# Routing of tokens to experts worked out pair by pair inside the mixing loop, in one graph layer on one core

## The chip, the cores and the metric

The program runs on one core of one Trainium2 chip. The metric is the device time of one execution in microseconds (us). The kernel before took 1790.4 us (median of 3 runs, 1788.32 to 1790.41). All times below are in us from the start of the span of one profiled execution, unless they are marked ns.

## The reference: what is computed

The input is `x`, 1250 tokens of 1024 values (padded to 1280, that is 10 tiles of 128), and 20000 edges. The layer is

```python
xn = _layernorm(x)
x = x + gnn(xn, edges, W, b) + mix(xn, W_q, W_k, W_v, W_o)     # graph aggregation + linear attention
x = x + ffn(_layernorm(x), ...)                                 # 8 experts, 4 per token, plus a shared expert

logits = h @ router_w;  scores = softmax(logits);  top_i = top_k(scores + bias, 4)
w = scores[top_i] / sum(scores[top_i])
routed = sum over the 4 chosen experts of w * down_e(silu(gate_e(h)) * up_e(h))       # 1024 -> 512 -> 1024
shared = s_down(silu(s_gate(h)) * s_up(h))                                            # 1024 -> 256 -> 1024
```

The kernel computes each expert only for the tokens that chose it. So it must turn the choices into lists: for every expert the numbers of its tokens in order, cut into tiles of 128 rows, and a weight for each entry.

## The kernel before, in words

Every matmul of full precision is made of three fast ones (`mm3`, L113): each operand is split into a high and a low part, the high part by a copy on ACT (ScalarE), the low part by a subtraction on DVE (VectorE). The program is a row of phases. Each phase has its own semaphores. At its end all engines meet, the POOL engine (GpSimd) clears the semaphores one by one (`clear`, L48, the instruction at L53), and all engines meet again (L49) before the next phase starts. The leave-taking of the phase itself is recorded under L43.

- `features_and_aggregate` (L874) ends with the graph aggregation for 10 tiles. SP (the engine that here only issues transfers) stores each finished tile to the scratch tensor `x1` in device memory (L956), and at the end waits until the stores have landed (L960 and L961).
- `mix_share_and_route` (L1100) is the phase that the change rewrites. A loop over tiles t = 0 to 9 gives PE (TensorE) this order of work (L1593 to L1606): the first half of the mixing product `mix(t, 0)` (24 matmuls), `turn(t - 1)` (8 transposes of the normalised tile before), `down(s - 1)` and `gate_up(s)` of the shared expert for s = t - 3 while s is below `NT - KEPT` = 5, `mix(t, 1)`, the router's logits `route(t - 1)`, and `turn_a(s)`. DVE and ACT have orders of their own, written out by hand, that serve these steps (L1275, L1368). For DVE it is `add_mix(t, 0)` (add and statistics), `turned_low(t - 1)`, `add_down(s - 1)`, `activate(s)`, `add_mix(t, 1)`, `norm_stats(t)`, `take_logits(t - 1)`, `a_low(s)`.
- Behind the loop comes the tail. PE does the shared expert for the last `KEPT` = 5 tiles (s = 5 to 9, L1607 to L1647). Between these, DVE does the routing of all 10 tiles at once: softmax, rank of each expert by comparison of all pairs, selection, counts by two small matmuls (L1618, L1619), positions, then `slots_of(c)` for 8 chunks of 5 entries (L1484): a one-hot row of list columns (`slot_one`), a one-hot row of lanes (`lane_hot`), and with POOL (L1237) the products with token number and weight. `list_rows(c)` on PE (L1621) multiplies them and adds all up in one bank of the accumulator memory. Six last DVE instructions (L1510 to L1515) turn the sum into `to_rows`, `from_rows` and `row_weights`; the last releases `lists_done`. POOL waits for that, copies the first column of row numbers and gathers the first 128 rows (L1239 to L1244). SP stores the last five output tiles (L1212) and waits for them (L1213).
- `experts` (L1656) walks through the tiles of the lists in order, expert by expert (`by_expert`, L1683). There are 43 of them here. Per tile PE does `gate_up`, `turn_x` of the next tile, `down` of the tile before and `turn_a`; POOL gathers the rows of a coming tile and scatters the result of an earlier one with an adding transfer. The column of the lists that a tile uses is simply its running number g.

In the accumulator memory the logits, the counts and the lists share the bank `plog`. ACT must load a table (ACT_TABLE_LOAD) whenever it changes between square root, silu and exponential.

Of the kernel before, what the change touches and what calls it, by code (L numbers as in the profile page):

```python
# [6 lines left out]
F32 = mybir.dt.float32  # L7
# [866 lines left out]
def features_and_aggregate(nc, io, scr):  # L874

    with Phase(nc) as ctx:
# [21 lines left out]
        x1_in, x1_out = [sem(f"p4_x1_in{b}") for b in range(2)], [sem(f"p4_x1_out{b}") for b in range(2)]  # L898
# [6 lines left out]
        def _(sp):  # L905
# [41 lines left out]
            for t in range(NT):  # L947
# [8 lines left out]
                sp.dma_start(scr["x1"][t, :, :], x1[:, t % 2, :]).then_inc(x1_out[t % 2], 16)  # L956
                if t + 2 < NT:
                    sp.wait_ge(x1_out[t % 2], 16 * (t // 2) + 16)
                    load_x(t + 2)
            for b in range(2):  # L960
                sp.wait_ge(x1_out[b], 8 * NT)  # L961

# [131 lines left out]
RING = 5  # L1094
KEPT = 5
LAG = 3
CHUNK = 5


def mix_share_and_route(nc, io, scr, out):  # L1100

    with Phase(nc) as ctx:
        sb = lambda n, s, d=F32: ctx.enter_context(nc.sbuf_tensor(n, s, d))
        home = lambda tensor: nc.lookup_mloc(tensor).addr
        ps = lambda n, s: ctx.enter_context(nc.psum_tensor(n, s, F32))
        sem = ctx.sem
        G = 2 * SHARED
        arena, used = home(scr["matrix_lo"]), [16 * 1024]

        def small_tile(name, shape, d=F32):  # L1110

            size = -(-4 * math.prod(shape[1:]) // 32) * 32
            used[0] += size
            assert used[0] <= 32 * 1024
            return nc.alloc_sbuf_tensor_at(name, shape, d, offset=arena + used[0] - size)

        m_hi, m_lo = scr["matrix_hi"], scr["matrix_lo"]
        xT_hi, xT_lo = scr["xT_hi_ring"], scr["xT_lo_ring"]
        x1, xn = sb("p5_x1", [T, RING, D]), scr["rows"]
# [16 lines left out]
        pcount = plog[:, 256:256 + 2 * NT * EXPERTS].rearrange("p (k w) -> p k w", k=2)  # L1136
        plist = plog[:, 0:3 * SLOTS]

        r_in = sem("p5_r_in")
        xT_in, x1_in = [sem(f"p5_xT_in{b}") for b in range(2)], [sem(f"p5_x1_in{b}") for b in range(RING)]  # L1140
        x1_more, y_last = [sem(f"p5_x1_more{b}") for b in range(NT - RING)], sem("p5_y_last")
# [7 lines left out]
        y_mm, y_done, y_out = sem("p6_y_mm"), sem("p6_y_done"), [sem(f"p6_y_out{b}") for b in range(RING)]  # L1149
        consts, link_step, bias_in, exp_in, exp_done = sem("r_consts"), sem("r_step"), sem("r_bias_in"), sem("r_exp_in"), sem("r_exp_done")  # L1150
        sel_ready, counted, count_taken = sem("r_sel_ready"), sem("r_counted"), sem("r_count_taken")
        lane_done, slot_found, slot_two_done, slot_third_done = sem("r_lane_done"), sem("r_slot_found"), sem("r_slot_two_done"), sem("r_slot_third_done")
        listed, lists_done, from_set = sem("r_listed"), sem("r_lists_done"), sem("r_from_set")
        half = lambda h: slice(h * HALF, (h + 1) * HALF)
        tok = lambda c: slice(c * T, (c + 1) * T)
        y_dram = out.rearrange("(t p) d -> t p d", p=T)

        W = NT * EXPERTS
        lanes_i, lanes = small_tile("r_lanes_i", [T, P], I32), small_tile("r_lanes", [T, P])
        sc, ez = small_tile("r_scores", [T, NT, EXPERTS]), small_tile("r_exp", [T, NT, EXPERTS])  # L1160
        row_max, row_sum = small_tile("r_max", [T, NT]), small_tile("r_sum", [T, NT])
        bias, absent = small_tile("r_bias", [T, 1]), small_tile("r_absent", [T, NT])
        tri_i, tri = small_tile("r_tri_i", [T, EXPERTS, EXPERTS], I32), small_tile("r_tri", [T, EXPERTS, EXPERTS])
        full_i, full = small_tile("r_full_i", [T, EXPERTS, NT], I32), small_tile("r_full", [T, EXPERTS, NT])
        kth_i, kth = small_tile("r_kth_i", [T, TOP, EXPERTS], I32), small_tile("r_kth", [T, TOP, EXPERTS])
        below_i, below = small_tile("r_below_i", [T, T], I32), small_tile("r_below", [T, T], BF16)
        all_ones = small_tile("r_ones", [T, T], BF16)
        gt, eq = small_tile("r_gt", [T, NT, EXPERTS * EXPERTS]), small_tile("r_eq", [T, NT, EXPERTS * EXPERTS])
        rank, sel, sel_b = small_tile("r_rank", [T, NT, EXPERTS]), small_tile("r_sel", [T, NT, EXPERTS]), small_tile("r_sel_b", [T, NT, EXPERTS], BF16)
        wts, pos = small_tile("r_wts", [T, NT, EXPERTS]), small_tile("r_pos", [T, NT, EXPERTS])  # L1170
        before, within = small_tile("r_before", [T, NT + 1, EXPERTS]), small_tile("r_within", [T, 2, W])
        over, tiles, base = small_tile("r_over", [T, EXPERTS, NT]), small_tile("r_tiles", [T, EXPERTS + 1]), small_tile("r_base", [T, EXPERTS])
        span = small_tile("r_span", [T, EXPERTS, EXPERTS])
        row_of, row_i = small_tile("r_row", [T, TOP, NT]), small_tile("r_row_i", [T, TOP, NT], I32)
        slot_i, slot_of, lane_of = small_tile("r_slot_i", [T, TOP, NT], I32), small_tile("r_slot", [T, TOP, NT]), small_tile("r_lane", [T, TOP, NT])
        token_i = small_tile("r_token_i", [T, NT], I32)

        entry = small_tile("r_entry", [T, 3, TOP * NT])
        entry_hi = small_tile("r_entry_hi", [T, TOP * NT], F32R)
        token = small_tile("r_token", [T, NT])  # L1180
        is_kth, picked = gt[:, :, 0:TOP * EXPERTS], eq[:, :, 0:TOP * EXPERTS]
# [7 lines left out]
        def _(sp):  # L1189
            for t in range(2):  # L1190
                load_piece(sp, x1[:, t, :], scr["x1"], t, x1_in[t])
# [814 lines left out]
```

## Time and profile before

| what | value |
|---|---|
| median of 3 runs | 1790.4 us |
| the profiled execution, its own time | 1789.38 us |
| its span in the trace | 1787.5 us |
| PE busy | 1650.4 us (92% of the span) |
| DVE, ACT, POOL busy | 40%, 23%, 15% |
| mean granted clock of PE | 0.967 of full speed |
| bytes moved by transfers | 210.94 MB, 118 GB/s in the mean |

The span is the time between the first and the last instruction of the trace; the execution's own time is 1.9 us longer. PE is busy nearly all the time, so what counts is the time in which it idles or runs at a lower clock, and which wait ends last there. In rows of instructions, "[idle before <-releaser]" tells how long the engine idled ahead of the instruction and what let it go on. The end of a matmul is modelled, so busy times of PE overlap a little. An engine's name with a q (PEldq, SPq, POOLq) is that engine's sequencer, and PEld is the loading of weights into PE.

### The profile page before, as it was taken

What the parts mean: (1) busy time and instruction counts of PE and PEld (TensorE: products, weight loads), DVE (VectorE), ACT (ScalarE), POOL (GpSimd) and SP (SyncE); (2) the same over time, 40 slices, a digit from 0 to 9 for tenths busy, and PEclk for the clock granted to TensorE, in tenths of its full rate; (3) what the DMA queues carried; (4) which work ended last, traced back from release to release, by engine and by line L of the source; (5) the groups of instructions that cost most, each with busy time, mean ns of one, the idle gap of its engine ahead of it and who ended that gap; (6) DMA issues with size and microseconds to landing.
All of it is one profiled execution on the core that took longest, in us unless ns stands there. A gap on an engine that the chain in (4) does not pass through costs nothing. (4 is left out here: it accounts for less than half of the span.)

```text
span 1787.5 us, 23519 instructions
## 1 busy us (share of the span) xinstructions
PE 1650.4 (92%) x7839; PEld 1322.9 (74%) x7840; DVE 710.3 (40%) x1351; ACT 414.2 (23%) x736; POOL 263.2 (15%) x453
## 2 busy tenths in 40 slices
PE   6999868999699998999987699999999999999996
PEld 5878745665388786787775588888888888888885
DVE  8431287665423222433456423333151515142421
ACT  3231141111211200121110323232141414141411
POOL 3212121110000000000003022212121212122221
PEclk9999989999799999899998799999999999999998
DMA  7411032221534653522340524344353636353222
GB/s 291 156 36 36 24 122 77 77 76 48 202 115 153 248 190 139 202 109 104 118 175 36 189 59 145 103 145 112 59 190 59 199 59 195 59 153 94 59 53 58
DMA packets 77892, 210.94 MB, mean 118 GB/s; under 512 B 7032, under 2 KB 30328, under 8 KB 77840
## 3 DMA queue, kind: packets, MB, share of 16 engines
q1 hardware_dynamic: 63696, 160.88, 25.2%
q0 software_dynamic: 14144, 49.36, 12.3%
q8 instruction: 34, 0.56, 0.1%
q14 instruction: 18, 0.15, 0.0%
HBM read 152.76 MB, written 59.51 MB: 119 GB/s over the span
## 5 line engine op out<-in xcount | busy, mean ns | idle before, releaser
L1829 DVE TENSOR_TENSOR p_a<-p_sg,p_u 128x512 f32<-128x512 f32 x43 | 29.6, 688 | 341.8 <-PE p_u L117 341.8
L115 PE MATMUL p_y<-p_d_hi,p_aT_lo 128*128 128x512 f32 x364 | 148.7, 408 | 9.6 <-DVE p_aT_lo L1360 8.2
L115 PE MATMUL p_g<-p_gu_hi,p_xT_lo 128*128 128x512 f32 x344 | 139.7, 406 | 5.3 <-DVE p_gu_lo L1813 4.0
L117 PE MATMUL p_y<-p_d_hi,p_aT_hi 128*128 128x512 f32 x364 | 144.4, 397 | 0.0
L116 PE MATMUL p_y<-p_d_lo,p_aT_hi 128*128 128x512 f32 x364 | 143.2, 393 | 0.0
L116 PE MATMUL p_g<-p_gu_lo,p_xT_hi 128*128 128x512 f32 x344 | 135.2, 393 | 0.0
L117 PE MATMUL p_g<-p_gu_hi,p_xT_hi 128*128 128x512 f32 x344 | 135.2, 393 | 0.0
L117 PE MATMUL p_u<-p_gu_hi,p_xT_hi 128*128 128x512 f32 x344 | 133.9, 389 | 0.0
L115 PE MATMUL p_u<-p_gu_hi,p_xT_lo 128*128 128x512 f32 x344 | 133.9, 389 | 0.0
L116 PE MATMUL p_u<-p_gu_lo,p_xT_hi 128*128 128x512 f32 x344 | 133.9, 389 | 0.0
L79 POOL TENSOR_TENSOR spare<-spare 1x1 f32<-1x1 f32 x213 | 40.1, 188 | 563.1 <-DVE p_y L1834 224.1
L77 ACT COPY spare<-spare 1x1 f32<-1x1 f32 x120 | 22.6, 188 | 375.7 <-PE p_g L117 163.3
L838 PE MATMUL p_acc<-p_row,p_col 128*128 x528 | 103.7, 349 | 5.8 <-issue 3.7
L1768 ACT CAST p_xT_hi<-p_xT 128x512 fp32r<-128x512 f32 x88 | 47.4, 590 | 247.4 <-PE p_xT L1870 247.4
L785 DVE TENSOR_SCALAR p_row<-p_nodes,p_src 128x1280 f16 x176 | 97.8, 556 | 0.0
L1834 DVE TENSOR_SCALAR p_y<-p_y,row_weights 128x512 f32<-128x512 f32 x43 | 32.2, 750 | 162.6 <-PE p_y L117 155.1
L838 PEld LDWEIGHTS p_acc<-p_row,p_col 128*128 x528 | 51.9, 98 | 56.4 <-issue 20.1
L115 PEld LDWEIGHTS p_y<-p_d_hi,p_aT_lo 128*128 128x128 f32 x364 | 69.0, 190 | 23.5 <-DVE p_aT_lo L1360 9.3
L115 PEld LDWEIGHTS p_g<-p_gu_hi,p_xT_lo 128*128 128x128 f32 x344 | 65.2, 189 | 22.5 <-DVE p_gu_lo L1813 5.2
L117 PEld LDWEIGHTS p_y<-p_d_hi,p_aT_hi 128*128 128x128 f32 x364 | 69.2, 190 | 15.6
L116 PEld LDWEIGHTS p_y<-p_d_lo,p_aT_hi 128*128 128x128 f32 x364 | 69.4, 191 | 13.1
L115 PE MATMUL p_h<-matrix_hi,xT_lo_ring 128*128 128x512 f32 x160 | 65.1, 407 | 14.7 <-DMA xT_lo_ring<-xT_lo 14.7
(328 smaller groups left out, 3464.4 us busy)
## 6 DMA issues: line engine op xcount, KB each, us to landing
gu_raw<-in_gate_up SPq DMA_DIRECT2D x64, 512.0 KB, 6.1
d_raw<-in_down SPq DMA_DIRECT2D x32, 512.0 KB, 6.5
p_x<-in_x SPq DMA_DIRECT2D x20, 512.0 KB, 5.3
xT_hi_ring<-xT_hi SPq DMA_DIRECT2D x20, 512.0 KB, 4.4
xT_lo_ring<-xT_lo SPq DMA_DIRECT2D x20, 512.0 KB, 5.9
AT_hi<-p_hi SPq DMA_DIRECT2D x10, 640.0 KB, 3.7
p_deg_at<-AT_hi SPq DMA_DIRECT2D x10, 640.0 KB, 3.9
p_at_hi<-AT_hi SPq DMA_DIRECT2D x10, 640.0 KB, 4.7
```

Source lines behind the costliest of these rows:

```text
L77: return self.nc.scalar.copy(at, zero)
L79: return self.nc.gpsimd.tensor_tensor(at, zero, zero, ALU.add)
L115: pe.matmul(out, lhs_lo, rhs_hi, start=start, stop=False)
L116: pe.matmul(out, lhs_hi, rhs_lo, start=False, stop=False)
L117: return pe.matmul(out, lhs_hi, rhs_hi, start=False, stop=stop)
L785: i = nc.vector.tensor_scalar(one(row, at, j), nodes[:, :], src2[:, bass.ds(p, 1), j], None, ALU.is_equal)
L838: m = pe.matmul(acc[b][k][0:T, 0:z - a], one(col, at, j), one(row, at, j)[:, a:z], start=False, stop=False)
L1768: nc.scalar.copy(xT_hi[:, h * HALF:(h + 1) * HALF], pxT[h][:, :]).then_inc(xT_hi_done, 1)
L1829: nc.vector.tensor_tensor(a[:, :], sg[:, :], pu[:, :], ALU.mult).then_inc(a_done, 1)
L1834: nc.vector.tensor_scalar(y[:, HALF:D], py[1][:, :], scr["row_weights"][:, bass.ds(g, 1)], None, ALU.mult).then_inc(y_dve, 1)
```

## The change

- Routing is done per pair of tiles, inside the loop: `shift_logits`, `choose`, `shares`, `places`, `entries` for pair q, and `one_hots`, `weigh_slots`, `list_rows`, `take_list` for each tile u = t - 4. The last pair (8, 9) and the lists of tiles 6 to 9 are left for the tail. The running counts are carried from pair to pair in `before`.
- The place of an entry in the lists no longer depends on the counts of the other experts: expert e owns the columns 10e to 10e + 9 (`REGION` = 80 columns in place of 64). A small table `slot_of` maps the running number of a tile to its column; the last phase reads it into a register for each gather and scatter on POOL, and computes the column from e on the other engines.
- Each tile's list product (4 matmuls of 240 columns) is closed at once and added to `lists` on DVE (`take_list`), in place of 40 matmuls of 192 columns kept in one open sum.
- The products with token number and weight go from POOL and DVE to ACT: 12 activations of 128x80 per tile (`weigh_slots`).
- `KEPT` goes from 5 to 4: the shared expert of tile 5 moves from the tail into the loop. The ring of turned tiles (`RING`) is 4, the ring of `x1` stays 5 (`XRING`).
- The tail has a new order on all three engines. POOL's constants are made at the start of the phase. The exponential table is loaded five times in place of once, and the spare square root stands in every tile of the loop.
- The waits for the stores of `x1` leave the end of `features_and_aggregate` and stand ahead of the loads that read them. The wait for the last output stores leaves the end of the phase and stands in `experts`, ahead of ACT's `split_d(0)` and POOL's first scatter.

```diff
@@ features_and_aggregate, sync
-                sp.dma_start(scr["x1"][t, :, :], x1[:, t % 2, :]).then_inc(x1_out[t % 2], 16)
+                sp.dma_start(scr["x1"][t, :, :], x1[:, t % 2, :]).then_inc(x1_out[t], 16)
...
-            for b in range(2):
-                sp.wait_ge(x1_out[b], 8 * NT)
-
@@ mix_share_and_route
-RING = 5
-KEPT = 5
+RING = 4
+XRING = 5
+KEPT = 4
 LAG = 3
-CHUNK = 5
+REGION = EXPERTS * NT
...
+            def weigh_slots(u):
+                b = buffer(u)
+                act.wait_ge(entry_ready, u // 2 + 1)
+                act.wait_ge(slot_found, u + 1)
+                for i in range(TOP):
+                    for k in range(3):
+                        z = nc.scalar.activation(slot_hot[b][:, i, k, :], slot_one[b][:, i, :], ACT.Copy, scale=entry[:, k, i, u % 2:u % 2 + 1])
+                z.then_inc(slot_done, 1)
...
             for t in range(NT):
-                s = t - LAG
+                s, u = t - LAG, t - 4
+                if t >= 3 and t % 2:
+                    choose((t - 3) // 2)
+                if t >= 4 and t % 2 == 0:
+                    entries((t - 4) // 2)
+                if u >= 0:
+                    one_hots(u)
                 add_mix(t, 0)
                 if t:
                     turned_low(t - 1)
-                if 0 < s <= NT - KEPT:
+                if 0 < s <= first:
                     add_down(s - 1)
-                if 0 <= s < NT - KEPT:
+                if t >= 3 and t % 2:
+                    shares()
+                    places((t - 3) // 2)
+                if 0 <= s < first:
                     activate(s)
+                if u >= 0:
+                    take_list(u)
                 i = add_mix(t, 1)
-                norm_stats(t, i)
+                normalise(t, i)
                 if t:
                     take_logits(t - 1)
...
+                if t >= 2 and t % 2 == 0:
+                    shift_logits(t // 2 - 1)
...
+            take_list(first)
             a_low(first + 1)
...
+            one_hots(first + 1)
+            shares()
+            activate(first + 2)
+            places(4)
             add_down(first + 1)
...
             a_low(first + 2)
+            entries(4)
+            one_hots(first + 2)
+            take_list(first + 1)
+            one_hots(first + 3)
+            tile_counts()
+            activate(first + 3)
+            take_list(first + 2)
             add_down(first + 2)
...
             a_low(first + 3)
+            take_list(first + 3)
+            dve.wait_ge(list_taken, NT)
@@ tensor
             for t in range(NT):
-                s = t - LAG
+                s, u = t - LAG, t - 4
                 mix(t, 0)
                 if t:
                     turn(t - 1)
+                if t >= 3 and t % 2:
+                    count((t - 3) // 2, t - 1, max(u, 0))
...
+                if u >= 0:
+                    list_rows(u, t - 1, (t - 1) // 2)
                 mix(t, 1)
...
             gate_up(first)
             turn(NT - 1)
             turn_a(first)
+            gate_up(first + 1)
+            route(NT - 1, 4, first)
             down(first)
...
+            list_rows(first, NT, 4)
             turn_a(first + 1)
+            gate_up(first + 2)
+            count(4, NT, first + 1)
             down(first + 1)
...
             turn_a(first + 2)
+            list_rows(first + 1, NT, 5)
+            gate_up(first + 3)
+            list_rows(first + 2, NT, 5)
             down(first + 2)
...
             turn_a(first + 3)
+            list_rows(first + 3, NT, 5)
             down(first + 3)
@@ experts
+            def slot_of(g):
+                return pool.value_load(scr["slot_of"][0:1, bass.ds(g, 1)], min_val=0, max_val=REGION - 1)
+
             def gather(g):
+                slot = slot_of(g)
                 pool.wait_ge(x_in, 16 * g)
                 hold(carrier, xT_mm, 2 * g)
-                nc.gpsimd.tensor_copy(from_cell[:, :], scr["from_rows"][:, bass.ds(g, 1)]).then_inc(from_set, 1)
+                nc.gpsimd.tensor_copy(from_cell[:, :], scr["from_rows"][:, bass.ds(slot, 1)]).then_inc(from_set, 1)
```

`choose(q)` is 11 DVE instructions (12 for the last pair), `shares` 5, `places` 10, `entries` 8, `one_hots` 2, `take_list` 1, and `tile_counts` 14. `shift_logits` is 2 and is followed by one activation on ACT.

## Rows read from the trace of the kernel before

**Rows 1.** Windows: length; busy PE, PEld, DVE, ACT, POOL; PEclk; DMA share; GB/s.

```profile
714.30:902.70 188.40, 183.59 (x871) 150.14 (x872) 73.87 (x166) 34.78 (x63) 6.53 (x11) 0.97 0.35 129
902.70:985.10 82.40, 62.50 (x273) 49.63 (x271) 53.07 (x130) 9.09 (x17) 14.77 (x14) 0.87 0.29 110
985.10:995.60 10.50, 0.03 (x1) 0.06 (x1) 0.00 (x0) 0.00 (x0) 1.22 (x2) 0.50 0.25 87
995.60:1787.50 791.90, 769.62 (x3620) 635.68 (x3620) 254.39 (x313) 228.08 (x399) 168.72 (x387) 0.99 0.41 111
```

**Rows 2.** Waits of PE from 700 to 1012: total us, times, longest.

```profile
PE p_aT L1576 <- DVE p_a L1356: 7.9, 4, 3.8
PE p_mix L115 <- PEq L49: 6.0, 1, 6.0
PE p_T L115 <- DVE p_nT_lo L1344: 3.2, 5, 0.9
```

**Rows 3.** End of the aggregation, by line (durations in ns, first and last start).

```profile
L956 SPq DMA_DIRECT2D x<-p_x x1: 327/327/327, 709.2 to 709.2; - x1
...
L961 SPq EVENT_SEMAPHORE  x1: 17/17/17, 711.8 to 711.8; - x1
...
L53 POOLq EVENT_SEMAPHORE_RANGE_CLEAR  x28: 37/38/38, 712.2 to 713.9; - x28
```

**Rows 4.** DVE in order of time, from tile t = 7 of the loop to t = 8.

```profile
875.10 0.41 DVE L1360 TENSOR_TENSOR p_aT_lo<-p_aT,p_aT_hi 128x256 fp32r<-128x256 f32 x1
879.02 0.69 DVE L1320 TENSOR_TENSOR p_x<-p_x,p_mix 128x512 f32<-128x512 f32 x1 [3.51 <-PE p_mix L117]
```

**Rows 5.** The same stretch, ACT.

```profile
865.82 1.28 ACT L1274 ACT_TABLE_LOAD   x1
867.11 0.20 ACT L1274 ACTIVATE spare<-spare 1x1 f32<-1x1 f32 x1
```

**Rows 6.** DVE in the tail, in order of time.

```profile
921.01 0.83 DVE L1424 TENSOR_TENSOR r_gt<-r_scores 128x640 f32<-128x640 f32 x1
...
933.93 1.99 DVE L1446 TENSOR_TENSOR r_before<-r_before,r_within 128x8 f32<-128x8 f32 x10
...
984.83 0.22 DVE L1515 TENSOR_TENSOR row_weights<-r_gt,p_log 128x64 f32<-128x64 f32 x1
```

**Rows 7.** ACT in the tail, an activation of 128x80.

```profile
918.84 0.27 ACT L1295 ACTIVATE r_exp<-r_scores 128x80 f32<-128x80 f32 x1 [5.43 <-DVE r_scores L1412]
```

**Rows 8.** PE in order of time: two matmuls in a row, last list product, next phase.

```profile
908.43 0.40 PE L117 MATMUL p_gu<-p_gu_hi,p_nT_hi 128*128 128x512 f32 x1
...
908.66 0.40 PE L115 MATMUL p_gu<-p_gu_hi,p_nT_lo 128*128 128x512 f32 x1
...
982.86 0.78 PE L1629 MATMUL p_log<-r_slot_hot,r_lane_hot 128*128 128x192 f32 x5 [2.32 <-DVE r_slot_hot L1492]
995.57 1.94 PE L1870 MATMUL p_xT<-ident,rows 128*128 128x128 f32 x8 [11.93 <-PEq L49]
```

**Rows 9.** Short stretches around idle times of PE, columns as in rows 1.

```profile
739.00:741.30 2.30, 0.76 (x4) 0.28 (x2) 2.27 (x5) 0.00 (x0) 0.00 (x0) 1.00 0.11 30
742.60:749.00 6.40, 6.40 (x19) 5.25 (x19) 2.17 (x9) 0.20 (x1) 0.00 (x0) 0.50 0.41 168
912.00:913.10 1.10, 0.05 (x1) 0.05 (x1) 1.10 (x5) 1.08 (x2) 0.00 (x0) 1.00 0.85 346
913.10:918.00 4.90, 4.90 (x30) 4.33 (x31) 1.13 (x11) 0.31 (x1) 0.00 (x0) 1.00 1.02 418
924.00:926.30 2.30, 0.03 (x1) 0.03 (x1) 2.16 (x7) 0.00 (x0) 0.00 (x0) 1.00 1.02 410
927.00:934.00 7.00, 6.12 (x16) 4.57 (x17) 1.16 (x5) 0.12 (x1) 0.00 (x0) 0.53 0.02 6
```

**Rows 10.** End of the phase, POOL's sequencer, by line (durations in ns).

```profile
L43 POOLq DRAIN  x1: 4910/4910/4910, 985.7 to 985.7; - x1
```

**Rows 11.** Change of expert near 1300: the load of a register on PE.

```profile
L1691 PEldq TENSOR_LOAD <-tiles x1: 298/298/298, 1298.5 to 1298.5; - x1
```

## What I expected before the run

> **What bounds the kernel now.** I read the stages first [rows 1], then the waits of PE [rows 2], then the stages that the change touches in order of time. PE is the engine that sets the time: it is busy for 183.6 of the 188.4 us of the mixing loop, and for 769.6 of 791.9 us in the experts. Two stretches are different. In the tail behind the loop PE is busy for 62.5 of 82.4 us, at a mean clock of 0.87, and DVE, with 53.1 us, has nearly as much to do. Then follow 10.5 us in which PE does nothing. The waits say why the tail is long: PE's transposes of the activation wait four times, 7.9 us in all, for DVE [rows 2], since DVE is in the middle of routing steps, and at the very end PE idles 2.3 us for the last one-hot products ahead of the last list product [rows 8]. So the tail is bound by DVE and PE taking turns. That is what the change attacks.
>
> **Part 1, the waits for stores.** SP issues the last store at 709.2 and leaves the aggregation when it has landed, at 711.8; 28 semaphores are then cleared from 712.2 to 713.9 and PE starts at 714.3 after 6.0 us idle [rows 2, 3]. Without the wait the phase can close when that store is issued, at about 709.5. That is 2.3 us sooner, and two semaphores fewer at 0.065 us each (1.7 us over 27 steps) make **-2.5 us**. The stores have all landed long before the loads that now wait for them, but for the last one, which is loaded at the end of the loop. Bounds: 0 if something else closes the phase late, -3.
>
> The other moved wait, for the output stores, gains nothing: the phase ends when POOL has drained its gather, which takes 4.9 us from 985.7 [rows 10], and the stores have landed before that. ACT now waits for them ahead of its `split_d(0)`, some 9 us into the experts. They are issued some 8 us before the experts start. I count 0.
>
> **Part 2, what the loop takes on.** Two matmuls of 512 columns follow each other in 0.23 us at full clock [rows 8]. So `gate_up` (24) costs PE 5.6 us and `down` (12) 2.8 us.
> - The shared expert of tile 5 moves in: 5.6 + 2.8 + 0.2 for `turn_a`, and 0.6 for the usual wait of `down`'s second half for `nT_lo` (3.2 us over 5 tiles [rows 2]): +9.2.
> - Six list products of 4 matmuls. Five of 192 columns take 0.78 us [rows 8], so four of 240 about 0.55: +3.3. The counts are two small matmuls, hidden where PE waits anyway: +0.1.
> - DVE. A small instruction costs 0.20 us (1.99 for 10), one of 640 elements 0.83 [rows 6], so I price 0.2 us and 1.0 ns per element. `choose` is then 2.8 us, `shares` 1.1, `places` 2.2, `entries` 1.7, `one_hots` 1.2, `take_list` 0.4. That is about 11.5 us for a pair of tiles. Ten tiles take 188.4 us, a pair some 38, and DVE was busy for 73.9 of the 188.4 [rows 1]. As a load it fits. What counts is the place. In tile 7 DVE is done with `a_low` at 875.5 and its next work comes at 879.0 [rows 4], so 3.5 us are free. On even tiles `entries` and `one_hots` (2.9 us) fit in. On odd tiles `shift_logits` (0.4), the exponential on ACT (0.3 [rows 7]), `choose` and `one_hots` make 4.7 us, so `add_mix` starts 1.2 us late, and `turned_low` behind it. The second half of `down` waits just for that. Tiles 5, 7 and 9 have a `down`: +1.0 each, **+3.0**. The products with token and weight are 12 activations on ACT, about 2.8 us, ahead of a `silu` that is wanted some 8 us later: 0.
> - The clock. In an odd tile PE then idles 1.6 us in one piece. The rows show both outcomes for that size: PE was busy for 0.76 us of 739.0 to 741.3 and then ran at 0.50 of full speed (the level of 1.2 GHz) from 742.6 to 749.0; it idled 1.1 us at 912 and stayed at 1.00 (2.4 GHz); after 2.3 us at 924 it fell to 0.53 for 7 us [rows 9]. A fall costs half its length, 3.4 us. Three stalls, about even chances, some shorter falls: **+3**, bounds 0 and +10.
>
> The loop grows by 9.2 + 3.3 + 0.1 + 3.0 + 3.0 = **18.6 us**.
>
> **Part 3, the tail.** I count from the start of `route(8)`, 902.7 before; the last list instruction is done at 985.1 there, so 82.4 us. For the new order I walk along the engines with the prices above.
> - PE: `route(8)` until 1.7, `gate_up(6)` 7.3, `turn(9)` and `turn_a(6)` 8.8, `gate_up(7)` 14.4, `route(9)` 16.1, `down(6)` 18.9, list 6 19.5, `turn_a(7)` 19.8, `gate_up(8)` 25.4. Nothing makes it wait up to here, for each step has another one ahead of it that hides DVE.
> - DVE: logits of tile 9 at 16.8, exponential back at 17.5, `choose(4)` (12 instructions, 3.0) 20.5, `add_down(6)` 21.8, `take_list(6)` and `a_low(7)` 22.6, `one_hots(7)` 23.8. ACT's `weigh_slots(7)` starts at 23.1, ends at 25.9, then the silu table (1.3 [rows 5]) and `silu(8)`: 27.6. `activate(8)` 28.0, just in time for PE, which has `count` and `down(7)` until 28.4.
> - From there DVE is the bound: `places(4)` 30.2, `add_down(7)` and `a_low(8)` 31.9, `entries(4)` 33.6, `one_hots(8)` 34.8, `take_list(7)` and `one_hots(9)` 36.4, `tile_counts` (14 instructions, three of 448 elements, 4.3) 40.7, `activate(9)` 41.1, `take_list(8)`, `add_down(8)` and `a_low(9)` 43.2, `take_list(9)` 43.6, five last instructions 44.8. PE ends `gate_up(9)` at 34.8 and idles until `weigh_slots(8)` is done at 36.9.
>
> I take 45 us: **-37.4**. Bounds 41 (ACT's activations at 0.2 us, DVE as in the densest rows) and 51 (half clock from the stall at 34.8 on, and each hand-over between engines 0.2 us dearer). `down(9)` and the last output store now run behind the lists and are hidden under POOL's gather.
>
> One page prices a step of this higher. The trace has a table load of 1.28 us and the activation starts 0.01 us behind it [rows 5]. The Trainium skill (ScalarE: Activation LUTs, "What ACT_TABLE_LOAD costs") adds a drain of some 1.38 us to every switch of sets; with it the two switches that stand on the way here would make the tail up to 2.8 us longer, and the time 1772.
>
> **Part 4, the end of the phase and the experts.** From the last list instruction to PE's first transpose stay 10.5 us [rows 1]: gather, drain, as many semaphores as before (one gone, one new). In the experts every engine loads one register more at each change of expert. Such a load takes PE's sequencer 0.3 us [rows 11], with some arithmetic behind it, and it issues it ahead of need: PE is busy for 769.6 of the 791.9 us of the stage with eight such loads in it [rows 1]. On POOL the column of a gather and a scatter is read ahead of their waits. I count 0; bounds 0 and +10 (7 changes of 0.8 us, and 0.1 us for each of 43 tiles).
>
> **Sum.** -2.5 + 18.6 - 37.4 = -21.3 us on the profiled execution's own 1789.4 us (its span and 1.9 us around it) gives 1768.1. That execution lies 1.0 us below the median of the runs, 1790.4. I forecast **1769 us**.
>
> **The rivals.**
> 1. *The loop's stalls don't cost clock, and the tail comes out at 43.* For: an idle time of 1.1 us did nothing [rows 9], and DVE may be back a little earlier than priced. 1769 - 3 - 2 - 1 for shorter stalls = 1763.
> 2. *Every odd tile's stall halves the clock for the long time, and so does the one in the tail.* For: 739 to 749 [rows 9]. Three times 3.4 in place of 3, and 3 more in the tail: 1769 + 7.2 + 3 = 1779.
> 3. *The experts pay for the registers.* For: 43 tiles repeat any small cost. Against: the load is issued ahead of need. 1769 + 10 = 1779.
> 4. *The tail isn't shortened by much.* DVE's routing of the last pair still stands in it as one chain with fixed costs per instruction; if hand-overs make it 60 us long in place of 45, and two stalls more cost clock, 1769 + 15 + 3 = 1787, no change.
> 5. *Slower.* DVE and ACT fall behind in every tile of the loop, not in odd ones alone: `add_mix(t, 0)` comes late by 2 us or more in tiles 3 to 9, and PE idles over 1.6 us each time. It decides from that length on, for then each stall also brings the clock down. Seven tiles at 1.5 us more and 3.4 us of clock are 34 us, less the 6 that the sum has already: 28, and four falls in the tail as there were before 3 more: 1769 + 31 = 1800. Against it: 3.5 us are free at that place [rows 4] and DVE's whole load is about half of the time.
>
> **How the numbers follow.** Forecast 0.42 (1765 to 1773), rival 1 0.20, rival 2 0.14, rival 3 0.08, rival 4 0.08, rival 5 0.08. A measurement of this kernel tells about 0.2%, 3.6 us, from no change. Faster than 1786.8: 0.42 + 0.20 + 0.14 + 0.08 and a quarter of rival 4, 0.86. Same: 0.06. Slower: 0.08. The range takes in rivals 1 to 3 and the unknowns of the walk: 1758 to 1781 leaves out rivals 4 and 5 and a few in a hundred below.
>
> **What would show it.** PE's idle time between aggregation and mixing is 3.5 us in place of 6.0. The waits of PE for `nT_lo` have 6 entries and are about 1.6 us long in tiles 5, 7 and 9. From the start of `route(8)` to the instruction that writes `row_weights` it is 45 us, and the longest wait of PE in it is ahead of the list product of tile 8. From there to PE's first transpose it is 10.5 us, and the experts take 792 us. The prediction is wrong if the clock falls in even tiles, if PE waits for `a` in the tail as before, or if the experts' stage is longer by more than 2 us.

## The result, and the profile after

The changed kernel takes 1767.0 us (median, 1765.4 to 1768.2) against 1789.6 us for the kernel before on the same chip. The ratio is 0.9874, with a 95% interval of 0.9857 to 0.9891. The forecast was 1769. The span of the profiled execution went from 1787.5 to 1763.6 us.

First the stages, as windows of the trace of the changed kernel: mixing loop, tail up to `row_weights`, close of the phase, experts. They answer to [rows 1]; the columns are the same.

```profile
710.83:916.09 205.26, 195.31 (x940) 159.90 (x941) 110.07 (x336) 64.11 (x153) 7.63 (x18) 0.98 0.33 119
916.09:960.48 44.39, 41.40 (x205) 33.79 (x203) 30.27 (x105) 20.48 (x63) 0.00 (x0) 0.96 0.51 198
960.48:971.70 11.22, 1.75 (x8) 1.16 (x7) 1.38 (x2) 0.00 (x0) 1.21 (x2) 0.77 0.34 109
971.70:1763.60 791.90, 769.88 (x3620) 635.15 (x3620) 257.39 (x313) 227.02 (x399) 169.43 (x387) 0.99 0.41 111
```

The table sets each stage beside the term of the sum. "Gap" is the time from the start of the last aggregation matmul to the start of the first mixing matmul.

| stage | before | after | difference | forecast |
|---|---|---|---|---|
| up to the last aggregation matmul | 708.0 | 706.9 | -1.0 | 0 |
| gap | 6.4 | 3.9 | -2.5 | -2.5 |
| mixing loop | 188.4 | 205.3 | +16.9 | +18.6 |
| tail | 82.4 | 44.4 | -38.0 | -37.4 |
| close of the phase | 10.5 | 11.2 | +0.7 | 0 |
| experts | 792.0 | 791.9 | -0.1 | 0 |
| sum | 1787.5 | 1763.6 | -23.9 | -21.3 |

The first line is chance. The work up to there does not change, and in the ten traces of the experiments below, which all share it, the stage ends between 706.4 and 709.0.

Of the 38.0 us of the tail, PE's idle time gives 16.9 (19.9 us before, 3.0 after) and its busy time 21.1 (62.5 and 41.4). The prediction named the 7.9 us that PE waited for `a`. A second wait for DVE in the old tail was a little longer (the same view of the kernel before):

```profile
PE p_y L115 <- DVE p_aT_lo L1360: 8.2, 5, 2.4
```

It is down to 0.5 us. In PE's busy time, the shared expert of tile 5 that moved into the loop is 8.6 us at the prices of the prediction. The clock makes at most some 9 us, an estimate from the mean clocks of the two tails (0.87 over 82.4 us, 0.96 over 44.4 us). No run takes these shares apart.

Now the waits of PE from 700 to 1000, which answer to [rows 2] (total us, times, longest).

```profile
PE p_xT L1925 <- PEq L49: 9.5, 1, 9.5
PE p_T L115 <- DVE p_nT_lo L1350: 6.4, 6, 1.6
PE p_mix L115 <- PEq L49: 3.5, 1, 3.5
...
PE p_log L1617 <- ACT r_slot_hot L1267: 2.5, 1, 2.5
PE p_log L1617 <- issue: 2.0, 1, 2.0
```

The four waits for `p_a` are gone, and the 6.0 us at the phase's start are 3.5. The waits for `nT_lo` have grown from 3.2 us (five) to 6.4 us (six). New are one of 2.5 us ahead of a list product, and one of 2.0 us for which the view names no releaser. To the last I had given no term. In order of time, these are PE's idle times of tile 9 of the loop:

```profile
906.40 0.47 PE L115 MATMUL p_T<-p_d_hi,p_aT_lo 128*128 128x512 f32 x1 [1.56 <-DVE p_nT_lo L1350]
...
909.97 0.46 PE L1617 MATMUL p_log<-r_slot_hot,r_lane_hot 128*128 128x240 f32 x2 [1.96 <-issue]
```

DVE in the same stretch shows what the second one waits for:

```profile
908.06 0.69 DVE L1371 TENSOR_TENSOR p_x<-p_x,p_T 128x512 f32<-128x512 f32 x1 [1.21 <-PE p_T L117]
908.66 0.17 DVE L1417 TENSOR_TENSOR r_wts<-r_exp,r_sel 128x16 f32<-128x16 f32 x1
...
909.68 0.19 DVE L1430 COPY r_within<-p_log 128x32 f32<-128x32 f32 x1
```

The copy at L1430 takes the counts out of the bank `plog`, and `list_rows(5)` may not write to the bank before that. The copy is the first step of `places(3)`, which stands behind `add_down(5)` and `shares`. In tiles 5 and 7 a `gate_up` lies between and hides it. Tile 9 has none.

The tail ends so on PE:

```profile
953.18 1.18 PE L1617 MATMUL p_log<-r_slot_hot,r_lane_hot 128*128 128x240 f32 x4 [2.46 <-ACT r_slot_hot L1267]
954.16 0.64 PE L115 MATMUL p_y<-p_d_hi,p_aT_lo 128*128 128x512 f32 x1
...
957.91 0.38 PE L1640 MATMUL p_aT<-ident,p_a 128*128 128x128 f32 x2
958.05 0.69 PE L1617 MATMUL p_log<-r_slot_hot,r_lane_hot 128*128 128x240 f32 x4
959.21 0.50 PE L115 MATMUL p_y<-p_d_hi,p_aT_lo 128*128 128x512 f32 x1 [0.47 <-DVE p_aT_lo L1366]
```

PE idles 2.46 us ahead of list 8, then begins `down(8)` at half clock (0.64 us for a matmul in place of 0.40), then `turn_a(9)` and list 9. On DVE nothing is idle there for over 0.7 us. These waits alone don't say whether DVE or PE sets the end, so the experiments begin there.

### The profile page after: what moved, and what is told of

It reads as the page before. It is cut to its first block and busy times, and to the rows that moved or that the text cites. A ratio compares the mean times of both kernels' runs of the same rounds, so it can differ in the third digit from the quotient of the medians.

```text
span 1763.6 us, 24113 instructions
## 1 busy us (share of the span) xinstructions
PE 1644.2 (93%) x7847; PEld 1319.0 (75%) x7848; DVE 728.5 (41%) x1498; ACT 453.8 (26%) x872; POOL 250.2 (14%) x447
## 5 line engine op out<-in xcount | busy, mean ns | idle before, releaser
L1790 POOL DMA_INDIRECT out_x<-p_y,p_to x43 | 75.1, 1748 | 25.8 <-issue 25.8
```

Source lines behind the costliest of these rows:

```text
L1790: pool.indirect_dma_start(out=out, out_offset=bass.IndirectOffsetOnAxis(ap=to_cell[:, 0:1].bitcast(U32), axis=0), in_=y[:, :], in_offset=N ...
```

## The experiments

All of them are edits of the changed kernel. They were timed in rounds beside the kernel before; `e_counts_twice` alone was run once.

### The wait for the stores put back

```diff
@@ features_and_aggregate, sync
                     sp.wait_ge(x1_out[t], 16)
                     load_x(t + 2)
+            for t in range(NT):
+                sp.wait_ge(x1_out[t], 16)
```

> The changed kernel with one thing undone: SP waits again for all ten stores of x1 at the end of the aggregation phase. My theory: PE's idle time between the last aggregation matmul and the first mixing matmul goes from 3.5 us back to about 5.9, so +2.4 us, 1769.4. Rival (the phase ends late for another reason, and the gain came from the two semaphores fewer or is chance): the idle time stays at 3.5 us, 1767. Either way the ledger's other stages stay within 1 us.

1768.9 us, ratio 0.9887 (0.9870 to 0.9903). This interval overlaps that of the changed kernel, so the times alone don't settle it. The trace does. The gap is 6.25 us, where it is 3.90 in the changed kernel: +2.35. The tail and the loop are as they were (44.5 and 205.5). PE's waits of this kernel:

```profile
PE p_mix L115 <- PEq L49: 5.9, 1, 5.9
```

So the wait alone made the 2.35 us. The two semaphores fewer carry the rest: 26 clears from 708.8 to 710.4 in the changed kernel, 28 from 712.2 to 713.9 before.

### The table of tiles behind the lists, and twice

```diff
@@ vector, tail (e_counts_last)
             one_hots(first + 3)
-            tile_counts()
             activate(first + 3)
...
+            tile_counts()
             add_down(first + 3)
@@ vector, tail (e_counts_twice)
             tile_counts()
+            tile_counts()
             activate(first + 3)
```

> The changed kernel with the 14 instructions of tile_counts (4.5 us in the trace) moved behind the one that writes row_weights. Theory A, the one on record, DVE alone is the bound of the end of the tail: from the start of route(8) to row_weights 39.9 us in place of 44.4, and the time about 1763. Theory B, PE and DVE bound it together: list 9 stands behind list 8, down(8) and turn_a(9) on PE, and list 8 waits for weigh_slots(8) on ACT. Then row_weights comes only 1 to 1.5 us sooner (43.2 us), PE's wait ahead of list 8 stays at 2.5 us, DVE then ends later than before (tile_counts stands ahead of add_down(9)), and the time is 1766 to 1768.

> The changed kernel with tile_counts run twice in its place, 4.5 us of DVE more. Theory A and theory B: DVE without a gap from activate(8) on, so row_weights 4.5 us later (48.9 us from route(8)), time 1771.5. Rival, there is slack on DVE behind tile_counts: under 2 us more.

With 4.5 us of DVE's work gone from ahead of `row_weights`, the tail is 44.5 us long: it doesn't get shorter at all. The time is 1768.3 us (ratio 0.9876, 0.9859 to 0.9892), where theory A had 1763. PE waits as before, and DVE now waits for PE and ACT (the two views of waits of this kernel, PE from 919 to 975 and DVE from 950 to 964):

```profile
PE p_log L1617 <- ACT r_slot_hot L1267: 2.5, 1, 2.5
...
DVE p_x L1371 <- PE p_y L117: 1.7, 1, 1.7
DVE p_a L1362 <- ACT p_sg L1249: 1.6, 1, 1.6
DVE p_x L1371 <- PE p_T L117: 1.5, 1, 1.5
```

With the work doubled the tail is 48.1 us, 3.75 more for 4.5 us of work, and 1770.0 us in the one run. So theory A, the one on record, falls. The end of the tail is a chain that begins when list 8 may go: list 8, `down(8)`, `turn_a(9)` and list 9 on PE, then `take_list(9)` on DVE. Theory B had 43.2 us for the first run, which was 1.3 too low. It put part of the end on DVE, and that part was none: from the start of list 8 to `row_weights` it takes 7.3 us in the changed kernel (3.1 of them at half clock) and 7.4 here (3.4 at half clock).

How far DVE is from being the bound can be read in the changed kernel. It has `a` of tile 9 ready at 956.57, and PE picks it up at 957.91, straight behind `down(8)`, so 1.3 us are free (the first line). With the work doubled PE waits there (the second line, of `e_counts_twice`):

```profile
956.15 0.42 DVE L1362 TENSOR_TENSOR p_a<-p_sg,p_gu 128x256 f32<-128x256 f32 x1
...
962.47 0.69 PE L1641 MATMUL p_aT<-ident,p_a 128*128 128x128 f32 x2 [2.88 <-DVE p_a L1362]
```

Counted from the start of list 8, `turn_a(9)` then comes 3.2 us later, which is 4.5 less 1.3. The other 0.55 us of the 3.75 come behind it, where PE runs at half clock after this wait.

### Places ahead of the activation

What lets list 8 go is `weigh_slots(8)` on ACT, which needs `entries(4)`, which needs `places(4)`. In the changed kernel DVE stands still ahead of that, waiting for ACT. ACT and DVE there, in order of time:

```profile
938.83 3.14 ACT L1267 ACTIVATE r_slot_hot<-r_slot_one,r_entry 128x80 fp32r<-128x80 f32 x12 [2.61 <-DVE r_slot_one L1460]
941.98 1.28 ACT L1249 ACT_TABLE_LOAD   x1
943.28 0.38 ACT L1249 ACTIVATE p_sg<-p_mix 128x256 f32<-128x256 f32 x1
...
943.75 0.42 DVE L1362 TENSOR_TENSOR p_a<-p_sg,p_mix 128x256 f32<-128x256 f32 x1 [3.52 <-ACT p_sg L1249]
944.09 0.18 DVE L1430 COPY r_within<-p_log 128x32 f32<-128x32 f32 x1
```

`places(4)` (from L1430 on) doesn't need the activation; it stands behind it by order alone. The edit moves it into those 3.5 us, with the counts behind the sixth chunk of `gate_up(8)`:

```diff
@@ tensor, tail
-            gate_up(first + 2)
-            count(4, NT, first + 1)
+            gate_up(first + 2, 5, lambda: count(4, NT, first + 1))
@@ vector, tail
+            places(4)
             activate(first + 2)
-            places(4)
```

> The changed kernel with one step of the tail moved: count(4) stands inside gate_up(8), behind its sixth chunk, and DVE does places(4) ahead of activate(8) in place of behind it, in the 3.6 us that DVE now waits for silu(8). Theory B (the tail's end is a PE chain that starts when weigh_slots(8) lets list 8 go, and that is late because places(4) stands behind activate(8)): weigh_slots(8) starts 2.2 us sooner, PE's idle time ahead of list 8 falls from 2.5 to about 0.3 us, the clock doesn't fall there, and route(8) to row_weights is 41 to 42.5 us in place of 44.4; the time 1763.5 to 1765. Theory A (DVE alone): its work from activate(8) on is 2.2 us less, row_weights 2.2 us sooner, with a time of 1765. The two differ in what PE does: with A it still idles ahead of list 8. Rival C, another step takes its place (silu(8) on ACT): under 1 us.

1763.9 us, ratio 0.9851 (0.9834 to 0.9867). The tail is 41.5 us, 2.9 less for 2.2 us of work moved. PE's wait ahead of list 8 is gone, and with it the stretch at half clock (waits of PE from 915 to 975):

```profile
PE p_log L1617 <- ACT r_slot_hot L1267: 0.2, 1, 0.2
PE p_log L1617 <- issue: 0.2, 1, 0.2
```

Theory B holds, in the size that it gave. Theory A had PE idle there still.

### Another order of the loop

In tiles 5 and 7 DVE does `one_hots` behind `turned_low`. In tile 9 it does `choose(3)` there, and on PE the counts now come behind the fifth chunk of `mix(9, 1)`, with list 5 ahead of them.

```diff
@@ vector, loop
-                if t >= 3 and t % 2:
+                if 3 <= t < NT - 1 and t % 2:
                     choose((t - 3) // 2)
...
-                if u >= 0:
+                if u >= 0 and (t % 2 == 0 or t == NT - 1):
                     one_hots(u)
                 add_mix(t, 0)
                 if t:
                     turned_low(t - 1)
+                if u >= 0 and t % 2 and t < NT - 1:
+                    one_hots(u)
+                if t == NT - 1:
+                    choose(3)
...
                     shares()
+                if t == NT - 1:
+                    take_list(u)
+                if t >= 3 and t % 2:
                     places((t - 3) // 2)
...
-                if u >= 0:
+                if 0 <= u < NT - 5:
                     take_list(u)
@@ tensor, loop
-                if t >= 3 and t % 2:
+                if 3 <= t < NT - 1 and t % 2:
                     count((t - 3) // 2, t - 1, max(u, 0))
...
-                    list_rows(u, t - 1, (t - 1) // 2)
-                mix(t, 1)
+                    list_rows(u, t - 1, 3 if t == NT - 1 else (t - 1) // 2)
+                mix(t, 1, (lambda: count(3, NT - 2, first)) if t == NT - 1 else None)
```

> The changed kernel with another order in tiles 5, 7 and 9 of the loop. Tiles 5 and 7: one_hots behind turned_low in place of ahead of add_mix. Tile 9: one_hots(5), add_mix, turned_low, then choose(3); count(3) inside the second half of mix(9), list 5 ahead of it, places(3) behind. My theory is that PE's idle times of 1.57 us in tiles 5, 7 and 9 are one_hots or choose ahead of add_mix on DVE, and the 1.96 us ahead of list 5 is the copy of the counts that stands behind add_down(5) and shares. Then the three fall to the usual 0.6 us and the fourth to nothing: the loop is 5.0 us shorter, 200.3 in place of 205.3, and the time 1762. Rival, an odd tile is bound elsewhere (ACT's square root or turned_high come late too): less than half of it, 1764.5 or more.

1761.9 us, ratio 0.9845 (0.9828 to 0.9861). The loop is 200.8 us, 4.5 less, and the waits of PE from 700 to 975 are the usual ones:

```profile
PE p_T L115 <- DVE p_nT_lo L1350: 3.4, 6, 0.6
```

The wait of 1.96 us ahead of list 5 is gone as well; 0.3 us for ACT are left there. So both causes that I read from the trace were the causes.

### Longer stalls: what they do to the clock

The diff is that of the first kernel; the second has `t >= 3` for the tiles and 10 for the 4.

```diff
@@ vector, loop
+                if t in (5, 7, 9):
+                    for _ in range(4):
+                        link(nc.vector.tensor_scalar(row_max[:, :], row_sum[:, :], 1.0, None, ALU.mult))
                 add_mix(t, 0)
```

> The changed kernel with four small DVE instructions that do nothing (0.2 us each) ahead of add_mix in tiles 5, 7 and 9. PE's idle time in these tiles goes from 1.57 to about 2.4 us. In the traces so far the clock never fell behind the 1.57 us, but did behind 2.46 us in the tail (half clock for 3 us). Theory: an idle time of that length brings the clock down in the loop too: 2.4 us for the work and 1.5 to 3.4 us for each fall, the time 1774 to 1779. Rival: in the loop, with PE busy on both sides, 2.4 us do nothing either: 1769.4.

> The changed kernel with ten such instructions (2.0 us) ahead of add_mix in each of tiles 3 to 9. This is my fifth rival made real. In the odd tiles there is no slack, so the idle time grows by 2.0 us to 3.6; in the even ones I guess 0.6 us of slack, so it grows by 1.4 to 2.0. If only the work counts: 3 x 2.0 + 3 x 1.4 and up to 2 for tile 3, 10 to 12 us, 1778. If every one of these six stalls also costs clock as the fall at tile 1 does (half clock for 6.8 us, 3.4 us lost), 20 us more, 1798, slower than the kernel before. If the clock falls in the odd tiles alone, 1788.

Four instructions more in three tiles: 1774.1 us (ratio 0.9914, 0.9898 to 0.9931). The loop is 210.8 us, 5.6 more. Windows of the trace, in pairs of an idle time and what follows, for tiles 5, 7 and 9:

```profile
807.81:810.20 2.39, 0.00 (x2) 0.03 (x1) 2.35 (x5) 2.37 (x10) 0.00 (x0) 1.00 0.00 0
810.20:817.00 6.80, 6.80 (x29) 5.52 (x30) 3.79 (x17) 1.15 (x1) 1.06 (x2) 1.00 0.19 77
857.14:859.53 2.39, 0.01 (x1) 0.03 (x1) 2.35 (x5) 2.37 (x10) 0.00 (x0) 1.00 0.00 0
859.53:865.00 5.47, 5.47 (x17) 4.34 (x18) 3.59 (x16) 1.16 (x1) 0.54 (x1) 0.69 0.23 96
908.02:910.40 2.38, 0.01 (x1) 0.03 (x1) 2.35 (x5) 2.36 (x10) 0.00 (x0) 1.00 0.00 0
910.40:918.80 8.40, 6.45 (x22) 4.97 (x23) 4.20 (x18) 1.37 (x2) 0.00 (x0) 0.80 0.00 0
```

The same 2.39 us of idle time left the granted clock at 1.00 once (tile 5) and brought it down twice, for 3.4 us each (matmuls spaced twice as far from 860.8 to 864.2, and from 915.4 to 918.8 in tile 9). In tile 9 the 1.95 us ahead of list 5 lie between the stall and the fall, so that fall may not be due to the 2.39 us alone. The sum is 3 x 0.82 us of idle time and twice half of 3.4 us, 5.9 in all; measured 5.6. In the changed kernel itself the same view has no fall behind its 1.57 us:

```profile
807.80:809.37 1.57, 0.01 (x1) 0.04 (x1) 1.57 (x4) 1.57 (x7) 0.00 (x0) 1.00 0.00 0
809.37:816.50 7.13, 7.13 (x31) 5.78 (x32) 3.79 (x17) 1.95 (x4) 1.06 (x2) 1.00 0.20 76
856.32:857.88 1.56, 0.00 (x1) 0.04 (x1) 1.56 (x4) 1.56 (x7) 0.00 (x0) 1.00 0.00 0
857.88:865.00 7.12, 7.12 (x31) 5.77 (x32) 3.79 (x17) 1.96 (x4) 1.06 (x2) 1.00 0.21 78
```

The loop of the changed kernel isn't safe from falls, though. `e_counts_last` has the same loop, line for line, and in its trace the clock fell in tile 9, behind a stall of 1.57 us and, 1.6 us later, the 1.95 us ahead of list 5 (the first window here):

```profile
909.69:911.64 1.95, 0.00 (x0) 0.03 (x1) 1.71 (x8) 0.55 (x2) 0.00 (x0) 1.00 0.00 0
911.64:913.12 1.48, 1.48 (x9) 1.30 (x10) 1.27 (x7) 0.00 (x0) 0.00 (x0) 1.00 0.00 0
913.12:916.53 3.41, 3.41 (x10) 2.67 (x9) 0.76 (x4) 0.00 (x0) 0.00 (x0) 0.50 0.00 0
```

From `route(7)` to `route(8)` it took 22.94 us there, and 21.39 in the changed kernel: 1.55 us for the fall. So the sentence in the expectation that the clock never fell behind the 1.57 us holds for tiles 5 and 7 only. In all seven traces that have this loop as it stands, 1 of 21 such stalls was followed by a fall, and tile 9 has the 1.95 us besides.

Ten instructions more in every tile from the fourth on: 1785.2 us (ratio 0.9976, 0.9966 to 0.9986), 18.2 us above the changed kernel. The loop takes 222.6 us, 17.4 more. PE idles 3.6 us in the odd tiles from 5 on and 1.8 to 1.9 in the even ones from 4 on; tile 3 has no `down` that could be late. That is 9.9 us more of waiting (the loop less PE's busy time is 19.9 us, and 10.0 in the changed kernel). The other 7.4 us are in PE's busy time (202.7 in place of 195.3): five falls, each with 2.9 to 3.4 us of matmuls at half clock, which cost 1.3 to 1.6 us each. They came behind all three stalls of 3.6 us and behind two of the three shorter ones. This is the fifth rival made real, and it still comes out 0.24% below the kernel before. The rival's mechanism is right (stalls do bring the clock down, though not every one), but it priced a fall at 3.4 us lost, and these cost less than half of that.

### Another order of the tail, and both together

The tail gets a new order on three engines (here for PE; DVE and ACT follow it, with the exponential ahead of `silu(7)`, `add_down(8)` and `add_down(9)` behind `row_weights`):

```diff
@@ tensor, tail
-            gate_up(first + 1)
-            route(NT - 1, 4, first)
-            down(first)
+            gate_up(first + 1, 3, lambda: route(NT - 1, 4, first))
             list_rows(first, NT, 4)
+            down(first)
             turn_a(first + 1)
-            gate_up(first + 2)
             count(4, NT, first + 1)
+            gate_up(first + 2, 1, lambda: list_rows(first + 1, NT, 5))
             down(first + 1)
             turn_a(first + 2)
-            list_rows(first + 1, NT, 5)
-            gate_up(first + 3)
-            list_rows(first + 2, NT, 5)
+            gate_up(first + 3, 3, lambda: list_rows(first + 2, NT, 5))
+            list_rows(first + 3, NT, 5)
             down(first + 2)
             turn_a(first + 3)
-            list_rows(first + 3, NT, 5)
             down(first + 3)
```

> The changed kernel with a new order of the tail alone: route(9) inside gate_up(7), the lists of tiles 6 and 7 and their products with token and weight earlier, the exponential ahead of silu(7), lists 8 and 9 both ahead of down(8), places(4) and tile_counts in the gaps of DVE, add_down(8) and add_down(9) behind row_weights. Theory B: PE idles 1 us or less in all, no clock fall; row_weights comes 38 us behind the start of route(8) (44.4 now), PE's last matmul 43.2 us behind it (46.1 now); the phase then ends behind DVE's last instruction or POOL's drain, some 5.5 us sooner, 1761.5. Rival: the close grows by what the tail loses, as the phase ends with the last output store or the drain: 1765 or more.

> The new order of the loop (tiles 5, 7, 9) and that of the tail together. If the gains add, 5.1 us from the loop as measured and 5.5 from the tail: 1756.5. Rival, they share a cause (the tail starts earlier but waits for the same thing): 1760 or more.

The tail alone: 1761.1 us (ratio 0.9836, 0.9820 to 0.9853); 38.0 us from `route(8)` to `row_weights`, as expected. Both: **1756.1 us** (ratio 0.9809, 0.9793 to 0.9825), 10.9 us below the changed kernel by the medians, 11.6 by the ratios to the kernel before. The gains add. Windows of this kernel, by the same four stages:

```profile
711.15:911.47 200.32, 195.04 (x940) 159.25 (x941) 109.72 (x335) 64.37 (x153) 7.64 (x18) 0.98 0.33 121
911.47:949.37 37.90, 37.27 (x193) 30.61 (x192) 28.96 (x104) 20.02 (x62) 0.00 (x0) 1.00 0.58 222
949.37:961.21 11.84, 4.53 (x21) 3.19 (x19) 3.03 (x5) 0.37 (x1) 1.22 (x2) 0.93 0.42 134
961.21:1753.22 792.01, 769.96 (x3620) 635.34 (x3620) 257.27 (x313) 227.07 (x399) 169.48 (x387) 0.99 0.41 111
```

In the tail PE is busy for 37.3 of 37.9 us at full clock, so another order of the same work can give at most 0.6 us more there.

### The wait for the output stores put back

```diff
@@ mix_share_and_route, sync
                 sp.dma_start(y_dram[t, :, :], x1[:, t % XRING, :]).then_inc(scr["y_last"], 16)
+            sp.wait_ge(scr["y_last"], 16 * XRING)
             sp.wait_ge(xn_out, 16 * NT)
```

> The changed kernel with the wait for the last five output stores put back at the end of the mixing phase on SP. The statement on record: moving it gained nothing, as POOL's drain behind the gather lasts longer than the stores: 0, from row_weights to PE's first transpose 11.2 us as now, 1767. Rival: the last store is issued 2.5 us behind row_weights in the new tail and lands behind the drain: 1 to 2 us later, 1768 to 1769.

1768.8 us, ratio 0.9879 (0.9862 to 0.9895). By times alone the interval holds the changed kernel's ratio, so they don't settle it. The trace does. The close takes 12.2 us in place of 11.2, and SP is now the last engine to leave the phase (records under L43, durations in ns, start in us):

```profile
L43 POOLq DRAIN  x1: 5576/5576/5576, 961.7 to 961.7; - x1
...
L43 SPq COMPARE_BRANCH  x1: 41/41/41, 968.0 to 968.0; - x1
```

POOL has drained at 967.3, but SP goes on only at 968.0. In the kernel before it reached that point at 986.6, with POOL's drain running until 990.6. So the moved wait was worth nothing in the old tail and is worth 0.7 us in the new one; the rest of the 1.0 is a drain that took 0.1 us longer and the hand-over behind it. The trace of the changed kernel says the same. Its last store is issued at 963.0 and takes 4.3 us to land, so it lands at 967.3, when POOL's drain has been over for 0.7 us:

```profile
L1204 SPq DMA_DIRECT2D out_x<-p_x x1: 332/332/332, 963.0 to 963.0; - x1
```

In `e_tail` and `e_both` the last store lands 2.6 and 3.2 us behind the end of the drain. The moved wait should be worth that much there, but this was not tried.

## Why the prediction was right, point by point

- **Store waits: right.** -2.5 forecast, -2.45 measured. The wait put back costs 2.35.
- **The output-store wait at 0: wrong by 0.7 to 1.0 us.** My reason, that the stores have landed before POOL's drain ends, holds for the tail before. The change also puts `down(9)` and the last store behind the lists, so the last store is issued at 963.0, 2.5 us behind `row_weights`. I had written down both moves and not set one against the other.
- **The loop: +18.6 forecast, +16.9 measured.** The waits for `nT_lo` grew from 3.2 to 6.4 us; the terms for it were 3.0 and the 0.6 of tile 5. The stalls are 1.57, 1.56 and 1.56 us in tiles 5, 7 and 9, as forecast. What is left for PE's added work is 16.9 - 3.2 - 2.0 = 11.7 us, against 12.0 (5.6 + 2.8 + 0.2 + 3.3 + 0.1). Two terms were wrong and partly cancel, which is luck. The clock was given 3 us and took none in this trace; the one fall that such a stall brought in another trace cost 1.55 us. And the 1.96 us ahead of list 5 in tile 9 had no term: the step that failed is that I followed the new waits on the shared bank nowhere in the loop. I walked the tail by it but not the last tile of the loop, where no `gate_up` covers it.
- **The tail: 45 us forecast, 44.4 measured, with a wrong reason for its last third.** The walk was right up to `activate(8)` (done at 28.0 by forecast and by trace), which waits for `weigh_slots(7)`, table and `silu(8)` on ACT. PE idles at the place that it named, for 2.46 us where I had 2.1. "From there DVE is the bound" is false: 4.5 us less of DVE's work gave nothing, while places moved ahead of the activation gave 2.9 us. The two chains lie within 1.3 us of each other, so the number came out right for either, and that is luck too. The sum took the half clock behind that stall for an upper bound only; it came, for 3.1 us. And in its account of the old tail it left out the 8.2 us of waits for `aT_lo`.
- **The table load: the lower price was right.** The trace of the changed kernel has a load of 1.28 us at 941.98 and the activation at 943.28, 0.02 us behind its end. The drain of some 1.38 us of the Trainium skill (ScalarE: Activation LUTs, "What ACT_TABLE_LOAD costs") is not seen here either. By it the activation would have started at 944.6, on the very path that sets list 8.
- **The close: +0.7 where 0 was forecast.** POOL's drain behind the gather took 5.48 us, where [rows 10] has 4.91. In the experiments it took 5.0 to 6.2. An output store that ran beside the gather isn't enough to explain it. In `e_counts_last` the gather took 5.3 us from issue to landing with a store beside it for its last 0.3 us only, and in `e_counts_twice` 4.2 us with one beside it for the first 0.1 and the last 0.7 us. What makes it longer stays open.
- **The experts: right.** 791.9 us against 792.0 with the additional registers, and 791.6 to 792.4 in the experiments. The third rival is out.
- **The rivals.** The time lies between the forecast and the first rival (1763): its half on the clock was right, its tail of 43 us was not. The second needed falls behind 1.6 us in the loop, and none came in this trace; the seven traces that share the loop have one between them. The fourth needed 60 us of tail. The fifth was built, and even so is not slower than the kernel before.

## What to carry to other kernels

When two engines hand work to each other in a tail, a trace without idle time on one of them doesn't make it the bound: take work away from it ahead of the end, and add some, before believing it. The time between a result being ready and the other engine picking it up shows the same (1.3 us here). Look for an engine that waits only by its order, as DVE did for 3.5 us ahead of a step that needed nothing of what it waited for; moving one step there gave more than the step is long, since the clock stayed up too. And when a shared bank gets a new wait, follow it through every tile, above all the one that lacks the work that covers it elsewhere.

## What the runs showed of the hardware

- The granted clock doesn't follow from the length of an idle time alone. Of 21 of 1.55 to 1.57 us in the loop, in seven traces, one was followed by 3.4 us at half clock. One of 1.62 us at tile 1 of the changed kernel was followed by 6.8 us at half clock. Of three of 2.39 us, two were followed by 3.4 us at half clock, and of six of 1.8 to 3.6 us five. In the first windows below PE is idle, then it is busy again for 0.46 us, and then the clock falls:

```profile
735.72:737.34 1.62, 0.00 (x2) 0.03 (x1) 1.62 (x4) 0.00 (x0) 0.00 (x0) 1.00 0.38 88
737.34:737.80 0.46, 0.46 (x5) 0.46 (x5) 0.45 (x1) 0.00 (x0) 0.00 (x0) 0.99 0.85 321
737.80:744.60 6.80, 6.80 (x24) 5.93 (x24) 2.90 (x10) 0.20 (x1) 0.00 (x0) 0.50 0.47 191
```

- A kernel with stalls of that size may also scatter more, though four runs each are few. The one with 2.39 us in three tiles ran from 1771.1 to 1778.1 us; the one with both new orders from 1755.0 to 1757.7.
- An output store that ran beside the gather took longer to land. Issued ahead of it, the last store of the kernel before took 2.6 us (983.9 to 986.6), and so did the last but one in the changed kernel (958.8 to 961.4). The first store issued while the gather ran took 4.3 us in the changed kernel and 4.4 to 5.5 us in eight of the experiments. The gather itself took 4.1 us before and 4.2 to 5.4 us in the eleven others, but it was long in `e_counts_last` too (5.3 us), nearly without a store beside it. These are readings of traces; no run changed this alone.
